# A graph network on one core: the sets of edge counts of layer 0's first part spread evenly over its groups, through three buffers, unrolled

**Profiler page.** One profiled execution on the slowest core, in us unless ns is written; L12 is line 12 of the kernel. 1 busy time (PEld: TensorE's weight loads), 2 busy tenths in 40 slices (PEclk: granted clock), 3 DMA queues, 4 the chain that ended last, 5 costly groups with the idle time before them and its releaser, 6 DMA issues.

```text
span 5630.6 us, 71035 instructions
## 1 busy us (share of the span) xinstructions
PE 4788.8 (85%) x21358; PEld 3523.9 (63%) x21358; DVE 2495.1 (44%) x7334; ACT 3705.4 (66%) x3174; POOL 4044.8 (72%) x4195
## 2 busy tenths in 40 slices
PE   5566666667887999999799999989999988999997
PEld 3333333335665877777677777767777767777775
DVE  7698888983333233333233333333333332333333
ACT  3465666665665877777577777666776766777774
POOL 2677777756775777777677777767777776777776
PEclk9788878878998999999899999999999999999998
DMA  5665555546668777778777777877777787777775
GB/s 187 210 203 190 190 184 191 190 163 213 210 208 265 225 226 228 226 227 262 235 225 226 218 231 222 278 220 218 225 222 221 220 281 217 208 217 218 212 218 152
DMA packets 830938, 1222.46 MB, mean 217 GB/s; under 512 B 88449, under 2 KB 656130, under 8 KB 823954
## 3 DMA queue, kind: packets, MB, share of 16 engines
q1 hardware_dynamic: 629888, 669.78, 39.0%
q0 software_dynamic: 200288, 546.90, 31.4%
q10 hardware_dynamic: 434, 1.81, 0.1%
HBM read 1031.88 MB, written 186.25 MB: 216 GB/s over the span
## 4 chain that ended last, share of the span: by engine, by line
POOL 63%; issue 21%; PE 8%; DMA 3%; DVE 2%; ACT 1%; POOLq 1%; DVEq 0%; SPq 0%; ACTq 0%
POOL messages L826 63%; PE four_ps L1835 3%; DMA messages<-table,src_stage 2%; PE agg_ps L1705 1%; DMA raw<-adjacency 1%; PE four_ps L1650 1%; PE four_ps L1776 0%; DVE gate_r L1193 0%; ACT counts L1020 0%; ACT room L981 0%; PE agg_ps L1712 0%; PE r_ps L1721 0%; PE r_ps L1658 0%; POOLq L149 0%; PE z_ps L1721 0%
## 5 line engine op out<-in xcount | busy, mean ns | idle before, releaser
L826 POOL DMA_INDIRECT messages<-table,src_stage x4151 | 4010.9, 966 | 1501.7 <-issue 1254.9
L1020 ACT ACTIVATE counts<-raw 128x2048 fp32r<-128x2048 uint8 x1624 | 2635.8, 1688 | 507.9 <-PE four_ps L1835 292.3
L1835 PE MATMUL four_ps<-counts,parts 128*128 128x512 f32 x11368 | 2795.4, 403 | 87.4 <-ACT counts L1020 71.7
L1835 PEld LDWEIGHTS four_ps<-counts,parts 128*128 128x128 f32 x11368 | 2150.3, 191 | 638.2 <-issue 177.9
L1292 DVE TENSOR_TENSOR selection<-agg_ps,dst_stage 128x1024 fp32r<-128x1024 bf16 x522 | 634.9, 1216 | 2430.2 <-PE agg_ps L1712 2428.5
L1705 PE MATMUL agg_ps<-messages,selection 128*128 128x256 f32 x4151 | 700.9, 316 | 344.9 <-DMA messages<-table,src_stage 337.8
L981 ACT ACTIVATE room<-four_ps 128x784 uint8<-128x784 f32 x832 | 638.1, 821 | 418.8 <-PE four_ps L1776 413.4
L1705 PEld LDWEIGHTS agg_ps<-messages,selection 128*128 128x128 f32 x4151 | 597.9, 207 | 402.2 <-DMA messages<-table,src_stage 333.6
L1776 PE MATMUL four_ps<-room 128*128 128x392 bf16 x1664 | 465.1, 394 | 296.2 <-DVE room L1427 166.6
L1426 DVE TENSOR_SCALAR room<-room 128x392 bf16<-128x392 f16 x1664 | 547.8, 329 | 70.0 <-PE four_ps L1776 54.5
L1776 PEld LDWEIGHTS four_ps<-room 128*128 128x128 bf16 x1664 | 124.4, 107 | 596.6 <-ACT room L981 369.7
(11 more groups left out here) (174 smaller groups left out, 2478.3 us busy)
## 6 DMA issues: line engine op xcount, KB each, us to landing
raw<-adjacency SPq DMA_DIRECT2D x812, 448.0 KB, 4.2
adjacency<-room SPq DMA_DIRECT2D x52, 1568.0 KB, 6.0
messages<-table,src_stage POOLq DMA_INDIRECT x4151
parts<-table SPq DMA_DIRECT2D x35, 1792.0 KB, 13.1
table<-table_stage SPq DMA_DIRECT2D x108, 512.0 KB, 3.0
h_old<-states SPq DMA_DIRECT2D x120, 256.0 KB, 5.1
states<-h_new SPq DMA_DIRECT2D x108, 256.0 KB, 4.7
table<-room SPq DMA_DIRECT2D x12, 512.0 KB, 3.0
```

The costliest lines, as they stand in the source:

```text
L826: nc.gpsimd.indirect_dma_start(messages[:, slot, t, :, :].rearrange("p i f -> p (i f)").bitcast(F32), None, table[k.layer % 2], bass.Indir ...
L1020: nc.scalar.activation(to, of, ACT.Copy).then_inc(expanded, 1)
L1835: last = mm(strip_ps, parts[:, block, half, :], counts[:, p % 2, at, :], start=(p == 0 and at == 0 and half == 0), stop=(p == PIECES - 1 a ...
```

**Starting point.**

| | before |
|---|---|
| median of 3 runs | 5637.86 us |
| profiled execution | 5632.32 us |
| its span, first to last instruction | 5630.6 us |
| mean granted PE clock, share of full speed | 0.933 |
| PE, weight loads, DVE, ACT, POOL busy | 4788.8, 3523.9, 2495.1, 3705.4, 4044.8 us |
| gathers of messages (line 826) | 4151, 4010.9 us busy, 966 ns in the mean |

**Reference program.**

```python
h = relu(layernorm(x))
s = relu(h @ enc_w1.T + enc_b1) @ enc_w2.T + enc_b2
for w in conv_w:                                    # 5 layers
    m = s @ w
    agg = segment_sum(m[src], dst, 12500)           # sum over incoming edges
    gi, gh = agg @ gru_wih.T + gru_bih, s @ gru_whh.T + gru_bhh
    r, z = sigmoid(gi_r + gh_r), sigmoid(gi_z + gh_z)
    n = tanh(gi_n + r * gh_n)
    s = (1 - z) * n + z * s
out = x + sigmoid(relu(relu(s) @ dec_w1.T + dec_b1) @ dec_w2.T + dec_b2)
```

**Modification.** The 416 sets are numbered through, and `sets_to(step)` says how many are multiplied by the end of each of the part's 100 steps: 416 / 97 a step in the mean, 4 or 5 in each, none in the last 3. There are three buffers of one-hots (the third lies in `counts` and `raw`, which part two uses first), so a set's one-hots wait for the set three before. DVE makes one set before the first step and is then one set ahead of PE. The loops of SP, ACT, DVE and PE are replaced by plain Python loops over the 100 steps, with constant addresses and semaphore values. The loads of `parts` 0 to 4 and the first `load_old` are issued ahead of all stores. The state of chunk 23 keeps its steps 1 to 3; its table still comes behind the last step.

```diff
-TAIL_SETS = CHUNK_SETS // TAIL_GROUPS
+SETS = DENSE_CHUNKS * CHUNK_SETS
+BUILD_STEPS = GROUPS - EARLY * STEPS
+HOTS = 3
...
+def sets_to(step):
+    return min(SETS, -(-SETS * (step + 1) // (BUILD_STEPS - 3)))
...
+        behind = taken[0] + 2 * BLOCKS * QUARTER // 4
+        low_at = behind + SET * KEYS // 2
+        key_hot.append(room[:, behind:low_at].bitcast(BF16).rearrange("p (t k) -> p t k", t=SET))
+        low_hot.append(room[:, low_at:low_at + SET * P // 2].bitcast(BF16).rearrange("p (t k) -> p t k", t=SET))
...
 # SP
-                iteration(0)
-                load_portion(0, QUARTERS, LAST)
-                with sp.Fori(1, EARLY) as i:
-                    iteration(i)
...
+                for portion in range(QUARTERS + 1):
+                    load_portion(0, portion, LAST)
+                load_old(EARLY, J, 0, None)
+                for step in range(BUILD_STEPS):
+                    i, s = divmod(step, STEPS)
+                    v = i + (k.v - 1)
+                    for quarter in range(QUARTERS * DENSE_CHUNKS):
+                        if sets_to(step - 1) < (quarter + 1) * Q_PAIRS // SET_PAIRS <= sets_to(step):
+                            store_quarter(quarter)
+                    if s == 3 and i > 0:
+                        new_state(0, v, None, i + (EARLY - 1), J)
+                        load_old(i + EARLY, LAST_J if i + EARLY == LAST else J, 0, v)
+                    if s == 5 and i > 0:
+                        new_table(0, v, None, i + (EARLY - 1), J)
+                new_table(0, k.v + EARLY - 1, None, LAST - 1, J)
...
 # ACT
+                for step in range(BUILD_STEPS):
+                    i, s = divmod(step, STEPS)
+                    v = i + (k.v - 1)
+                    if i > 0 and s == 3:
+                        candidate(v, J)
+                    for q in range(sets_to(step - 1) * SET_PAIRS, sets_to(step) * SET_PAIRS):
+                        count_edges(q)
+                    if i > 0 and s == 1:
+                        gates(v, J)
+                    if i > 0 and s == 4:
+                        make_table(v, J, r_ps)
+                make_table(k.v + EARLY - 1, J, r_ps)
...
 # DVE
-                wait(dve, built, i * CHUNK_PAIRS + (a - 1) * SET_PAIRS)
+                wait(dve, built, (m - HOTS + 1) * SET_PAIRS)
...
-                for s in range(TAIL_GROUPS):
-                    for t in range(TAIL_SETS // 2):
-                        one_hots(EARLY, TAIL_SETS * s + t)
...
+                for step in range(BUILD_STEPS):
+                    i, s = divmod(step, STEPS)
+                    c = i + c0
+                    v = i + (k.v - 1)
+
+                    a, e = min(SETS, sets_to(step - 1) + 1), min(SETS, sets_to(step) + 1)
+                    middle = a + (e - a + 1) // 2
+                    for m in range(a, middle):
+                        one_hots(m)
+                    select_next(k, c, s, TAIL_GROUPS)
...
+                    combine(k, c, s)
+                    if i > 0 and s == 2:
+                        before_candidate(v, J, r_ps, z_ps)
+                    if i > 0 and s == 3:
+                        after_candidate(0, v, None, J, h_old[0])
+                    if i > 0 and s == 5:
+                        low_halves(v + CHUNKS, J, r_ps)
+                    for m in range(middle, e):
+                        one_hots(m)
+                add(k, LAST, TAIL_GROUPS - 1)
+                low_halves(k.v + EARLY - 1 + CHUNKS, J, r_ps)
...
 # PE
+                sum_group(k, k.c0 - 1, STEPS - 1)
+                for step in range(BUILD_STEPS):
+                    i, s = divmod(step, STEPS)
+                    v = i + (k.v - 1)
+                    sum_group(k, i + k.c0, s)
+                    if step == 0:
+                        place_group(k, k.c0 - 1, STEPS - 1)
+                    if i > 0 and s == 2:
+                        early_candidate(v, chunk_sum, h_old[0])
+                    for m in range(sets_to(step - 1), sets_to(step)):
+                        build_counts(m)
+                    if i > 0 and s == 1:
+                        early_gates(v, chunk_sum, (chunk_moved, i * 2 + 2 * k.moved), h_old[0], (h_loaded[0], i * 16 + 16 * k.old[0]))
+                    if i > 0 and s == 4:
+                        make_table(0, v, J, r_ps)
+                    place_group(k, i + k.c0, s)
+                make_table(0, k.v + EARLY - 1, J, r_ps)
```

More of the change, by code:

```diff
@@ L372, in gnn @@
         edge_keys = carve(2 * SUBS)
-        key_hot = carve(2 * SET * KEYS, BF16, 2).rearrange("p (a t k) -> p a t k", a=2, t=SET)
-        low_hot = carve(2 * SET * P, BF16, 2).rearrange("p (a t k) -> p a t k", a=2, t=SET)
+        key_hot = [carve(SET * KEYS, BF16, 2).rearrange("p (t k) -> p t k", t=SET) for _ in range(HOTS - 1)]
+        low_hot = [carve(SET * P, BF16, 2).rearrange("p (t k) -> p t k", t=SET) for _ in range(HOTS - 1)]
         key_cols = carve(KEYS, FP16, 2)
@@ L586, in new_table, with store_quarter @@
                     store_out(n, c, j)
[L588 to L592, removed]
+            def store_quarter(q):
+                sp.wait_ge(counts_out, (q + 1) * Q_PAIRS)
+                sp.dma_start(adjacency[q, :, :], quarter_counts[:, q % 2, :]).then_inc(counts_stored[q % 2], 16)
             def load_piece(k, i, p):
@@ L967, in sigmoid_out, with count_edges @@
                 nc.scalar.activation(out_stage[:, 0:j * P], out_stage[:, 0:j * P], ACT.Sigmoid).then_inc(dec_sig, 1)
-            def count_edges(i, q):
+            def count_edges(q):
                 quarter = q // Q_PAIRS
                 u = quarter % 2
[L973 to L977, removed]
+                if q % Q_PAIRS == 0 and quarter > 1:
+                    act.wait_ge(counts_stored[u], 16 * (quarter // 2))
+                act.wait_ge(built, q + 1)
                 at = q % Q_PAIRS * PAIR_NODES
@@ L1768, in decode_second, with build_counts @@
                 rows_of(dec_ps, decT, wblock(W_DEC2), j).then_inc(dec2_done, 1)
-            def build_counts(i, a):
-                pe.wait_ge(hot, i * CHUNK_SETS + (a + 1))
+            def build_counts(m):
+                pe.wait_ge(hot, m + 1)
                 for t in range(SET):
                     if t % 2 == 0:
-                        wait(pe, counts_out, i * CHUNK_PAIRS + (a * SET_PAIRS + t // 2 - 1))
-                    last = mm(four_banks[:, t, 0:KEYS], low_hot[:, a % 2, t, :], key_hot[:, a % 2, t, :], start=True, stop=True)
+                        wait(pe, counts_out, m * SET_PAIRS + t // 2 - 1)
+                    last = mm(four_banks[:, t, 0:KEYS], low_hot[m % HOTS][:, t, :], key_hot[m % HOTS][:, t, :], start=True, stop=True)
                     if t % 2 == 1:
@@ L1800, in building @@
-                iteration(0)
-                iteration(1)
-                with pe.Fori(2, EARLY) as i:
-                    iteration(i)
-                v = k.v + EARLY - 1
-                for s in range(TAIL_GROUPS):
-                    sum_group(k, LAST, s)
-                    if s == 2:
-                        early_candidate(v, chunk_sum, h_old[0])
-                    for a in range(s * TAIL_SETS, (s + 1) * TAIL_SETS):
-                        build_counts(EARLY, a)
-                        if s == 3 and a == s * TAIL_SETS + 1:
-                            place_group(k, LAST, s)
-                    if s == 1:
-                        early_gates(v, chunk_sum, (chunk_moved, 2 * (k.moved + EARLY)), h_old[0], (h_loaded[0], 16 * (k.old[0] + EARLY)))
-                    if s < 3:
-                        place_group(k, LAST, s)
```

116 lines of the change are left out of this document (11 added, 105 removed).

**After the run.** Run time went down by 0.64%.

The changed kernel takes 5597.52 us (median of 4 runs, 5596.19 to 5608.75), the kernel before 5636.78 beside it: a ratio of 0.9936, with an interval of 0.9923 to 0.9948, or 36 us less. The profiled execution took 5597.94 us (span 5596.2), 34.4 less than that of before. The forecast was 5596.

What follows compares the result with a forecast made beforehand. POOL's gathers and its waits were taken to bound the kernel. A wait shorter by 44.6 us, less 2.5 for slower gathers, gave 42 us: 5590 profiled, median 5596, range 5580 to 5618.

Steps and rivals of the forecast that it cites:

- The bound: Whole kernel: it lasts as long as POOL needs for its 4151 gathers and the time in which it issues none.
- The new wait: POOL's wait for `src_stage` ahead of part two: 12 us (10 to 18) instead of 56.6, gain 44.6.
- The four terms: Behind POOL's last gather: messages land 3, three matmuls 1.1, reduction and state 2.5, table's products to first gather 3.5 us.
- The candidate: Chunk 23's candidate, behind POOL's last gather: possibly later than the reduction, 5.4 us against 4.5, so 0.9 added.
- POOL beside more one-hots: Gathers of layer 0's first part: 81 more pairs beside them at 30 ns a pair cost 2.5 us.
- the rival on the other side: Every gather of the part slows through denser one-hots; decides at 0.052 us a gather, 5665 to 5735; chance 0.04.
- DVE and PE in the steps ahead: Steps before the tail: 3.9 us more a chunk stays hidden behind POOL, through third buffer and lead; zero on the path.
- PE and DVE fall behind: Rival in the steps ahead: third buffer brings nothing, 5602 to 5636, middle 5616 with 20 us lost; chance 0.10.
- Unrolling: Loops of the part: takes away DVE's pauses, 13.4 us in 6 places, and register work, all beside POOL; zero.
- The five loads: SyncE's queue at about 172 us: loads of `parts` 0 to 4 issued in a row cost the first gathers nothing.
- Part two as a block: From part two on: begins as before, first sum 20 us behind POOL's start, and what follows shifts unchanged.
- The sum: Whole kernel: 44.6 less 2.5 gives 42 us gained, profiled 5590, median 5596; chance 0.75.

**Why the prediction was right, and where its terms were not.**

*The bound* was as read: the time moved with POOL's gathers and waits in every run.

*The new wait: right.* Predicted 12, by rows 10.1; measured 9.87 and 11.92. The four terms came out at 2.5, 1.25, 2.5 and 3.6 for 3, 1.1, 2.5 and 3.5. The candidate, for which I added 0.9, was not late. The gain of this step was 46.7 us for 44.6.

*POOL beside more one-hots: mis-sized*, 14.1 us for 2.5, and the step's reasoning was wrong, not its row. I divided the part's 48 us by its pairs; half of the pairs would then cost half, and the run with half of them shows 12 ns of 77. So there is no fixed price of a pair. The direction is that of the rival on the other side, at a fourth of the 52 ns from which it decides. Its reason, one-hots that run on longer, explains a part at most: 236 gathers in runs became 331, of which the share of before would slow some 70 (an estimate), and 120 were. Nor does it order the other kernels of the table. With two buffers the mean goes from 1015 to 1001 with unrolling and to 1016 and 1008 in two kernels with the spread; each stands on one profile, and why is open.

*DVE and PE in the steps ahead: right on the path, for a wrong reason.* POOL waited for PE 1.5 us. But I let the third buffer and the lead do this; two buffers without the lead do it too (2.4). By the medians the third buffer rather costs: 0.9912 against 0.9936, 0.9952 and 0.9941 with three, some 14 to 23 us, though its interval overlaps slightly with two of the three, and the runs without lead, which differ in the buffer alone, were on two chips. Their profiles agree in the direction: part two begins at 1241.17 with two buffers and at 1254.27 with three. DVE is close to full, as the windows' row of 1106 to 1197 us shows (length, busy by engine, granted clock; before in the earlier trace rows):

```profile
1106.00:1197.00 91.00, 58.21 (x257) 29.25 (x255) 85.90 (x359) 60.24 (x81) 70.52 (x68) 0.89 0.58 193
```

85.9 of 91 us where 12 were idle before. The rival "PE and DVE fall behind" came true in the run with the lead on two buffers alone, and larger (5705) than its far end.

*Unrolling: wrong.* Counted as zero, it is worth some 10 us: DVE's pauses lay beside POOL, but without them the wait was 3.3 us shorter and the gathers 10.8. Why the gathers were shorter is not shown; more of them lay in runs of one-hots, not fewer (the table).

*The five loads: right.* PE's waits for messages from 165 to 300 us are as in the earlier trace rows (41.0 us in 7):

```profile
PE agg_ps L1669 <- DMA messages<-table,src_stage: 38.6, 8, 16.6
```

The loads' price alone was not run; POOL's 1.5 us of waiting for PE bound from above what came of it by way of PE. The working had the queue too fast: not 0.4 us an issue, for the transfer behind the five left at 196.50, and a load landed in 22.9 us (median) instead of 14.6. The first store still left at 210.38, as before.

*Part two as a block: right*, 493.1 us in both, from POOL's first gather of it to the end of its last.

*The sum.* 42 us predicted. Profile to profile 34.4 = 46.7 - 14.1 + 1.8 of small ends; medians 39.3; by the two ratios 36 and 27. So the gathers' error shows in the gain, and the time came out at 5597.5 in part because the profile of before lay 4.5 us below its median. There is luck in it too. From unrolling alone (0.9982) to two buffers with no lead (0.9912), which differ in the spread and the loads, the gain is 39 us, near the 42 forecast for the whole. Unrolling's 10 come on top and the third buffer's 14 to 23 go off; the prediction counted the one as nothing and the other as a help, and the two errors partly cancel.

*What stays open.* That gathers are slowed beside wide and narrow one-hots together, and that those of 1.28 us go in step with four pairs, is shown; what holds the gather there (the rows fit a gather that ends only at an edge between two one-hots) is argued, and what sets the share of slowed ones is open. The Trainium skill ("SBUF — State Buffer", Who interferes with whom) has VectorE in a two-port mode and GpSimd block each other for the whole instruction; no row shows the mode of these `tensor_scalar`. With half of the pairs the gathers are nearly free, so if every pair can block, the rule decides here at most how long, not how often.

**What to carry to other kernels.**

A stop of the engine that bounds the kernel is worth its whole length only if the work that is moved out of it costs that engine nothing elsewhere: here 46.7 us less of wait became a gain of 36, as the engine slowed down beside that work. Take such a price from runs with half of the work, not from an average over it. And try each part of a change alone: unrolling, counted as nothing, gained, and the third buffer, counted as a help, rather cost.

**What the runs showed of the hardware.**

An indirect gather of 128 rows on POOL takes 0.95 us, with 0.30 between two in every run. In runs of one-hots 11 to 37% of the gathers take 1.25 us or more (the table); at 1.28 us they begin 1.58 us apart, which is four pairs. One kind of one-hot alone leaves the mean at 957 to 959 ns; a `tensor_tensor` of 680 ns in place of four narrow ones raises it to 1070. Unrolling the loops of four engines moved the time by 0.18% (0.08 to 0.27) although none of them is the bound.
